# Zeros and key blocks moved to DMA, masks and expert output biases accumulated in PSUM, and a new order of steps

## The edit

- GpSimd no longer clears `va`, `vb`, and the second half of `kd` and `kdr`: SyncE copies a tile of zeros into `va`, `vb` and `kd` by DMA.
- The key blocks of all pairs and slices but the first go to `kd` by four DMAs each, issued on SyncE in a new step `keys`; `kdr` is made by one multiplication with a mask of its own rows.
- The mask rows are added in PSUM by a second matmul (`ident` x `maskrows`), so that the key's second half is one VectorE instruction, not two; `kall` has two buffers.
- The step `bias2` is gone; the output biases are added in PSUM inside the shared expert's `down`.
- `place` on VectorE is split into `place`, `owners` and `slotgates`; its PSUM bank is released after the first; the mask matrices have a step of their own, in two halves.
- The six quads of batches 0 and 1 come ahead of the shared expert's items of batches 0 to 2; the shared expert of batch 3 is last.
- Every time in the order table is new.

```diff
-    ITEMS = [("dense", 0, b) for b in range(DENSE)]
-    ITEMS += [("quad", k, q) for k in range(len(SORTED)) for q in range(QUADS[k])]
-    ITEMS += [("dense", pos, DENSE) for pos in range(NE)]
+    ITEMS = [("quad", 0, q) for q in range(QUADS[0])]
+    ITEMS += [("dense", 0, b) for b in range(DENSE)]
+    ITEMS += [("quad", 1, q) for q in range(QUADS[1])]
+    ITEMS += [("dense", pos, DENSE) for pos in (*range(1, NE), 0)]
...
+            zero(va[:, :, :, :].rearrange("p b h r -> p (b h r)"), values_zeroed)
+            zero(vb[:, :, :, :, :].rearrange("p b s g r -> p (b s g r)"), values_zeroed)
+            zero(kd[:, 2:4, :, :, :].rearrange("p b s g k -> p (b s g k)").bitcast(f32), keys_zeroed)
...
+                if name == "keys":
+                    n = b * SL + s
+                    if n > 0:
+                        sp.wait_ge(kall_ready, n + 1)
+                        if b == 1:
+                            sp.wait_ge(keys_zeroed, 16)
+                        for g in range(G):
+                            part = slice(g * R, (g + 1) * R)
+                            sp.dma_start(kd[part, 2 * b:2 * b + 2, s, g, :], kall[part, n % 2, :, :]).then_inc(keys_sent[n], 16)
...
-                    pool.memset(kdr[:, 2:4, :, :, :].bitcast(f32), 0.0)
-                    pool.memset(kd[:, 2:4, :, :, :].bitcast(f32), 0.0).then_inc(keys_zeroed, 1)
-                    pool.memset(va[:, :, :, :], 0.0)
-                    after(pool.memset(vb[:, :, :, :, :], 0.0))
+                    pool.wait_ge(values_zeroed, 32)
...
-                    after(nc.vector.scalar_tensor_tensor(krest[:, :, :], maskrows[:, 2 * b:2 * b + 2, :], cols[:, SL + i:SL + i + 1],
-                                                         khalf[:, n % 2, :, :], ALU.add, ALU.subtract))
-                    nc.vector.tensor_tensor(kall[:, :, :], shared(step)[:, 0:2 * KP].rearrange("p (b k) -> p b k", b=2),
-                                            krest[:, :, :], ALU.add).then_inc(kall_ready, 1)
+                    nc.vector.scalar_tensor_tensor(now, shared(step)[:, 0:2 * KP].rearrange("p (b k) -> p b k", b=2),
+                                                   cols[:, SL + i:SL + i + 1], khalf[:, n % 2, :, :], ALU.add, ALU.subtract).then_inc(kall_ready, 1)
...
-                    for g in range(G):
-                        part = slice(g * R, (g + 1) * R)
-                        nc.vector.tensor_copy(kdr[part, 2 * b:2 * b + 2, i, g, :], kall[part, :, KA:KP])
-                        last = nc.vector.tensor_copy(kd[part, 2 * b:2 * b + 2, i, g, :], kall[part, :, :])
-                    last.then_inc(kd_ready, 1)
+                    nc.vector.tensor_tensor(kdr[:, 2 * b:2 * b + 2, i, :, :], now[:, :, KA:KP].unsqueeze(2).broadcast_to([128, 2, G, KR]),
+                                            ownrows[:, :].unsqueeze(1).unsqueeze(3).broadcast_to([128, 2, G, KR]),
+                                            ALU.mult).then_inc(kd_ready, 1)
...
-                elif name == "bias2":
-                    xr = xb[:, b * T:(b + 1) * T, :]
-                    nc.vector.tensor_tensor(xr, shared(step).rearrange("p (t d) -> p t d", d=D), xr, ALU.add).then_inc(acc_ready, 1)
...
+                    if biased:
+                        mm(to, gateT[:, g, at], b2[:, :], start=True, stop=False)
...
-                    mm(shared(step)[:, 0:2 * KP], wkS[:, i, :, :], ctxT[:, 2 * b:2 * b + 2, :], start=True, stop=True)\
+                    mm(shared(step)[:, 0:2 * KP], wkS[:, i, :, :], ctxT[:, 2 * b:2 * b + 2, :], start=True, stop=False)
+                    pe.wait_ge(maskrows_ready, b + 1)
+                    mm(shared(step)[:, 0:2 * KP], ident[:, :], maskrows[:, 2 * b:2 * b + 2, :], start=False, stop=True)\
                         .then_inc(shared_full, 1)
```

More of the change, by code:

```diff
@@ L18 @@
         "at": ((0, 0),),
-        "PE": (-37.16,),
-        "ACT": (-37.17,),
+        "PE": (-40.87,),
+        "ACT": (-41.4607,),
     },
@@ L23 @@
         "at": ((0, 0),),
-        "PE": (-34.5,),
-        "ACT": (-33.7,),
+        "PE": (-40.2701,),
+        "ACT": (-29.7753,),
     },
@@ L28 @@
         "at": ((0, 0),),
-        "PE": (-26.19,),
-        "DVE": (-29.87,),
+        "PE": (-25.3613,),
+        "DVE": (-28.1458,),
     },
@@ L33 @@
         "at": ((0, 0),),
-        "DVE": (-32.61,),
+        "DVE": (-30.9718,),
+    },
+    "maskmat": {
+        "at": ((0, 0), (1, 0)),
+        "DVE": (-29.4517, -1.5497),
     },
@@ L37 @@
         "at": ((0, 0), (1, 0)),
-        "PE": (-25.24, 3.37),
-        "DVE": (-25.44, 3.17),
+        "PE": (-24.557, 4.3583),
+        "DVE": (-25.7368, 4.9842),
     },
@@ L42 @@
         "at": ((0, 0),),
-        "PE": (-2.0,),
-        "DVE": (-1.08,),
+        "PE": (-3.5498,),
+        "DVE": (-6.6851,),
     },
@@ L47 @@
         "at": ((0, 0),),
-        "PE": (-1.02,),
-        "DVE": (-0.68,),
+        "PE": (-1.2811,),
+        "DVE": (-1.7465,),
     },
@@ L52 @@
         "at": ((0, 0),),
-        "PE": (-0.14,),
-        "DVE": (0.31,),
+        "PE": (-0.009,),
+        "DVE": (-1.367,),
     },
@@ L57 @@
         "at": ((0, 0),),
-        "PE": (16.22,),
-        "DVE": (18.36,),
+        "PE": (15.4105,),
+        "DVE": (16.389,),
     },
@@ L62 @@
         "at": ((0, 0),),
-        "DVE": (6.05,),
+        "DVE": (4.0973,),
     },
@@ L66 @@
         "at": ((0, 0), (1, 0)),
-        "ACT": (31.96, 36.1),
+        "ACT": (31.5523, 35.9509),
     },
@@ L70 @@
         "at": ((0, 0),),
-        "ACT": (-30.88,),
+        "ACT": (-32.6817,),
     },
@@ L74 @@
         "at": ((0, 0),),
-        "DVE": (-39.74,),
+        "DVE": (-30.0785,),
     },
@@ L78 @@
         "at": ((0, 0),),
-        "DVE": (-29.42,),
+        "DVE": (-28.6515,),
     },
@@ L82 @@
         "at": ((3, 0),),
-        "DVE": (86.43,),
+        "DVE": (84.7087,),
     },
@@ L86 @@
         "at": ((0, 0),),
-        "ACT": (-14.75,),
+        "ACT": (-7.8556,),
     },
@@ L90 @@
         "at": ((0, 0), (1, 0)),
-        "PE": (64.18, 81.33),
+        "PE": (76.165, 82.3777),
     },
@@ L94 @@
         "at": ((0, 0), (1, 0)),
-        "PE": (55.03, 75.69),
-        "DVE": (55.16, 74.15),
+        "PE": (54.1414, 77.038),
+        "DVE": (54.3225, 71.9263),
+    },
+    "owners": {
+        "at": ((0, 0), (1, 0)),
+        "DVE": (62.7089, 73.5168),
+    },
+    "slotgates": {
+        "at": ((0, 0), (1, 0)),
+        "DVE": (61.8291, 75.6277),
     },
@@ L99 @@
         "at": ((0, 0), (1, 0)),
-        "POOL": (58.54, 75.87),
+        "POOL": (60.7191, 82.9237),
     },
@@ L103 @@
         "at": ((0, 0), (1, 0)),
-        "SP": (74.77, 81.04),
+        "SP": (64.3549, 75.4198),
     },
@@ L107 @@
         "at": ((0, 0), (1, 0), (2, 0)),
-        "POOL": (97.12, 98.26, 98.53),
+        "POOL": (107.1756, 111.5921, 111.6606),
     },
@@ L111 @@
         "at": ((0, 0), (1, 0), (2, 0)),
-        "DVE": (100.64, 107.09, 110.68),
+        "DVE": (100.9867, 108.7156, 112.4302),
     },
@@ L134 @@
         "at": ((0, 0), (0, 1), (0, 2), (0, 3), (1, 0), (1, 1), (1, 2), (1, 3)),
-        "PE": (-9.49, -4.21, -0.43, 1.4, 7.28, 13.36, 15.4, 20.09),
-        "ACT": (-8.82, -3.54, -0.4, 1.84, 6.79, 13.71, 15.41, 20.56),
-        "DVE": (-8.62, -3.55, 0.28, 2.63, 9.48, 14.19, 15.72, 19.39),
+        "PE": (-13.2163, -4.5469, 0.0484, 1.5892, 7.2807, 13.7931, 15.3152, 20.8671),
+        "ACT": (-12.2234, -4.7325, -2.2332, -0.346, 5.807, 12.7528, 16.9554, 21.4786),
+        "DVE": (-13.9359, -6.9631, -0.6012, 4.3455, 9.7693, 15.2854, 15.8584, 20.1741),
+        "SP": (-1.7037, 0.7313, 6.0067, 7.5718, 17.8272, 17.8932, 27.4585, 34.15),
     },
@@ L140 @@
         "at": ((0, 0), (1, 0), (2, 0), (3, 0)),
-        "DVE": (-44.51, 0.08, 10.99, 36.01),
-        "POOL": (-34.09, -32.04, -31.21, 42.63),
+        "DVE": (-46.5313, -1.596, 18.7624, 34.002),
+        "POOL": (-29.8485, 20.9032, 21.6162, 40.7115),
     },
@@ L145 @@
         "at": ((0, 0), (1, 0), (2, 0), (3, 0)),
-        "PE": (-24.56, 5.38, 22.17, 43.23),
-        "ACT": (-23.92, 5.15, 23.11, 44.6),
+        "PE": (-22.6209, 4.6194, 23.01, 44.5949),
+        "ACT": (-22.1302, 2.8037, 24.1351, 44.558),
     },
@@ L150 @@
         "at": ((0, 0), (1, 0), (2, 0), (3, 0)),
-        "POOL": (24.31, 32.37, 32.41, 34.75),
+        "POOL": (21.8906, 29.8077, 38.0469, 40.5434),
     },
@@ L154 @@
         "at": ((0, 0), (1, 0), (2, 0), (3, 0)),
-        "PE": (22.84, 42.6, 64.33, 84.46),
-        "ACT": (23.95, 42.57, 63.99, 83.13),
+        "PE": (22.3263, 42.6, 64.2984, 82.6205),
+        "ACT": (23.2789, 42.751, 64.7568, 84.4128),
     },
@@ L159 @@
         "at": ((0, 0), (1, 0), (2, 0), (3, 0)),
-        "PE": (24.96, 43.19, 64.35, 84.97),
-        "DVE": (26.12, 43.25, 64.71, 84.96),
+        "PE": (24.96, 44.2579, 64.9874, 84.3378),
+        "DVE": (26.0645, 46.1286, 65.0413, 83.7496),
     },
@@ L164 @@
         "at": ((0, 0), (1, 0), (2, 0), (3, 0)),
-        "DVE": (26.12, 47.28, 65.21, 85.38),
```

(110 more changed lines are left out.)

77 lines of the change are left out of this document (40 added, 37 removed).

## The computation

```python
# attention: x, ctx -> x
Q, K, V = heads(layernorm(x) @ Wq + bq), heads(ctx @ Wk + bk), heads(ctx @ Wv + bv)
sc = where(mean(abs(ctx), -1) > 0.8, Q @ K.T / sqrt(8), -inf)
x = x + (nan_to_num(softmax(sc)) @ V) @ Wo + bo
# experts: top 2 of 8, and the shared one
flat = layernorm(x)
weights = top2(softmax(flat @ router_w + router_b))
shared = gelu(flat @ sw1 + sb1) @ sw2 + sb2
h1 = gelu(einsum('td,edh->teh', flat, rw1) + rb1)
x = x + shared + einsum('ted,te->td', h1 @ rw2 + rb2, weights)
```

## The kernel as it stood

| | before |
|---|---|
| median of 3 runs | 278.7 us (278.59 to 280.71) |
| the profiled execution's own time | 279.22 us |
| its span | 277.5 us |
| busy PE, DVE, ACT, POOL | 218.4, 207.9, 144.8, 114.5 us |
| the chain that ended last, by engine | PE 28%, DVE 23%, POOL 20%, issue 13%, ACT 8%, DMA 5% |
| the 1 MB load of expert weights | 5.4 us from issue to landing |
| the product with the output biases: add on DVE, one batch | 0.68 us |
| key half on DVE (`kall`), one pair and slice | 0.50 us |
| scatter of sorted rows, 24 transfers issued by POOL | 23.7 us |
| gather of expert outputs, 24 transfers issued by POOL | 30.9 us |

### Its profile

One profiled execution on the slowest core, in us unless ns is written; L12 is line 12 of the kernel. 1 busy time (PEld: TensorE's weight loads), 2 busy tenths in 40 slices (PEclk: granted clock), 3 DMA queues, 4 the chain that ended last, 5 costly groups with the idle time before them and its releaser, 6 DMA issues.

```text
span 277.5 us, 5273 instructions
## 1 busy us (share of the span) xinstructions
PE 218.4 (79%) x1572; PEld 128.5 (46%) x1572; DVE 207.9 (75%) x610; ACT 144.8 (52%) x289; POOL 114.5 (41%) x154
## 2 busy tenths in 40 slices
PE   2467879875889678889587876999998699979580
PEld 1333634322244333354234333356886678857480
DVE  6958998899797497775998842645988294879664
ACT  2241133653366579847535314769655836679420
POOL 5680310029000703666217789100272004888770
PEclk9996589999799999999997979999999799999865
DMA  6100007494000000000001115500012932541312
GB/s 186 39 0 1 7 6 226 118 258 125 2 1 1 1 4 1 2 1 2 0 3 48 57 50 111 117 0 2 5 50 75 191 107 59 160 116 32 86 43 82
DMA packets 30523, 16.47 MB, mean 59 GB/s; under 512 B 12316, under 2 KB 29217, under 8 KB 30497
## 3 DMA queue, kind: packets, MB, share of 16 engines
q1 hardware_dynamic: 28657, 12.86, 18.1%
q0 software_dynamic: 1536, 3.15, 4.0%
q10 hardware_dynamic: 304, 0.13, 0.2%
HBM read 5.58 MB, written 7.86 MB: 48 GB/s over the span
## 4 chain that ended last, share of the span: by engine, by line
PE 28%; DVE 23%; POOL 20%; issue 13%; ACT 8%; DMA 5%; POOLq 1%; DVEq 0%; SPq 0%; ACTq 0%
POOL kd L636 10%; POOL xg L626 8%; PE banks L1279 6%; DVE mx L969 5%; PE banks L1109 3%; PE banks L1262 3%; PE banks L1248 3%; PE banks L1240 2%; PE banks L1272 2%; ACT pr L781 2%; DVE kdr L932 2%; DMA w<-xg 2%; DVE xn L954 2%; ACT w L792 1%; DVE krest L923 1%
## 5 line engine op out<-in xcount | busy, mean ns | idle before, releaser
L969 DVE TENSOR_REDUCE mx<-banks 128x2 f32<-128x308 f32 x128 | 54.5, 472 | 7.6 <-PE banks L1248 7.2
L781 ACT ACTIVATE pr<-banks 128x512 f32<-128x512 f32 x80 | 45.5, 588 | 13.0 <-PE banks L1262 12.6
L1248 PE MATMUL banks<-kd,qs 128*128 128x308 f16 x128 | 35.1, 307 | 13.6 <-DVE mx L969 11.4
L592 POOL TENSOR_TENSOR rstd<-varp,powc 128x4 f32<-128x4 f32 x8 | 8.5, 1059 | 89.3 <-DVE varp L829 89.3
L636 POOL DMA_INDIRECT kd<-yg,slot x24 | 30.9, 1287 | 22.7 <-DMA yg<-pr 15.7
L1183 PE MATMUL banks<-w2h,hh 128*128 128x128 f16 (+1 forms) x176 | 35.1, 230 | 5.2 <-DVE hl L840 5.2
L1184 PE MATMUL banks<-w2l,hh 128*128 128x128 f16 (+1 forms) x176 | 35.1, 230 | 0.0
L1185 PE MATMUL banks<-w2h,hl 128*128 128x128 f16 (+1 forms) x176 | 35.1, 230 | 0.0
L626 POOL DMA_INDIRECT xg<-setup,slot x24 | 23.7, 987 | 15.1 <-DVE slot L1050 8.2
L1248 PEld LDWEIGHTS banks<-kd,qs 128*128 128x128 f16 x128 | 12.5, 99 | 35.9 <-issue 27.0
L840 DVE TENSOR_TENSOR hl<-w,hh 128x1024 f16<-128x1024 f32 x22 | 26.9, 1221 | 2.6 <-ACT hh L726 2.3
(11 more groups left out here) (224 smaller groups left out, 482.8 us busy)
## 6 DMA issues: line engine op xcount, KB each, us to landing
yg<-pr SPq DMA_DIRECT2D x10, 256.0 KB, 2.6
xg<-zeros SPq DMA_DIRECT2D x1, 1536.0 KB, 7.0
xs<-in_x SPq DMA_DIRECT2D x4, 256.0 KB, 3.7
w<-in_L_ffn_rw SPq DMA_DIRECT2D x1, 1024.0 KB, 5.4
xg<-zeros SPq DMA_DIRECT2D x1, 1024.0 KB, 10.8
out_x<-xb SPq DMA_DIRECT2D x4, 256.0 KB, 2.2
xg<-setup,slot POOLq DMA_INDIRECT x24, 2.2
kd<-yg,slot POOLq DMA_INDIRECT x24, 3.1
```

The lines of the kernel that those rows point to most:

```text
L781: act.activation(pr[:, k % PR, :], banks[:, SCOREB + k % 2, :], ACT.Exp, scale=SCALE).then_inc(exp_done, 1)
L969: nc.vector.tensor_reduce(mx[:, s, 2 * c:2 * c + 2, t], banks[:, n % MAXBANKS, 0:2 * KEYS].rearrange("p (g k) -> p g k", k=KEYS), axis=AX. ...
L1248: mm(banks[:, n % MAXBANKS, 0:2 * KEYS], qs[:, b % 2, s, t * 128:(t + 1) * 128], kd[:, b, s, 2 * c:2 * c + 2, 0:KEYS], start=True, stop=Tr ...
```

## A guess before measuring

The prediction took GpSimd's gathers to bound the end and VectorE the attention part; 278.7 - 6 (end) - 5 (attention part) + 1 (TensorE) = 268.7 us, taken as 268, between 260 and 278.

## Timing with the edit

Faster: a run takes 5.9% less time than it did.

| | before | after |
|---|---|---|
| median | 279.44 us (278.59 to 280.71) | 263.59 us (261.17 to 264.94) |
| ratio | | 0.941, 95% interval 0.935 to 0.947 |
| span of the profiled execution | 277.5 us | 262.6 us |
| last sums of the attention part taken | 185.8 us | 174.7 us |
| from there to the end | 91.7 us | 87.9 us |

What follows compares the result with a forecast made beforehand.

Steps and rivals of the forecast that it cites:

- 6 us less at the end: End of the kernel: with quads ahead of three dense items, gathers start earlier and TensorE's last item sets the end; about 6 us less.
- 5 us less in the attention part: Attention part: of some 12 us of VectorE time freed, the kernel's other waits let through perhaps 5 us.
- 1 us lost on TensorE: Attention part: eight more matmuls of half a microsecond, 4 us, where TensorE isn't full; 1 us lost.
- some 12 us of VectorE's time freed: Attention part: 4.5 us from key-step halves, most of 5.5 us of block copies, 2.7 us from four bias additions.
- The forecast's 5.5 us for the block copies: Key steps: block copies alone are 2% of the chain, 5.5 us, most of which VectorE loses.
- off the path: GpSimd's clearing work: it goes too, but was claimed off the path, with no gain counted.
- The strongest rival: SyncE's queue: key blocks behind 2 MB of weights, maxima steps wait 3 to 6 us, about 284 us; slower over 1%: 0.13.
- three items, 11 us, earlier: Last stage: the sixteen gathers of batches 0 and 1 start about three items, some 11 us, earlier.
- those of batch 2 would hide: Last stage: the eight gathers of batch 2 have nine dense items to hide behind.
- TensorE's last item would set the end: Kernel's end: TensorE's last item near 268 us, its addition of 1.04 us, and the store.

## Afterwards

### Why the prediction was right in its direction and range, and wrong in its parts

The forecast was 268 us, from 260 to 278; 263.6 us were measured. It summed 6 us less at the end, 5 us less in the attention part, and 1 us lost on TensorE. By the last sums of the attention part as a mark, 3.8 us were won at the end and 11.1 us in the attention part. The net gain ahead of the mark was forecast 7 us too small, the one behind it 2 us too large. The two errors go opposite ways, so that the total lay in the range is in part luck.

**Main cause.** The 15.9 us come from three things that work together: less work for VectorE and GpSimd in the attention part, an order of its steps fitted to what is left, and quads first with the last stage's new order. By the mark most of it falls to the attention part, whose last sums are taken at 174.7 us instead of 185.8. With the key steps put back on VectorE and the clears on GpSimd the kernel took 269.5 us, 6.3 us more by the ratios, and lost 8.1 of those 11.1 us. With the old order of the attention part it took 271.3 us, 7.7 us more, and lost 9.1 of the 11.1. With the old sequence of items and the last stage's old order it took 275.4 to 277.3 us, 12 to 13 us more. These prices add up to more than the whole gain, so no one of them is "the" cause, and the gain cannot be shared out among them. In the attention part neither half works alone: the freed work keeps 2.0 us in the old order, and the old work in the new order took 287.0 us against 280.7 for the kernel before. How the remaining 3.0 of the 11.1 us divide between the bias step, the split of the block assignment and the mask step is not known; putting the bias step back was tried only with the old sequence of items, where it moved the last sums 5.1 us back (179.3 to 184.4 us).

**The step that failed: 5 us in the attention part, with no term for the order.** The forecast counted some 12 us of VectorE's time freed, let 5 us of it through, and gave the new order of all steps nothing. The time freed was 16.3 us: the key steps went from 23.1 to 9.5 us of VectorE and the bias additions from 2.7 us to none. (The forecast's 5.5 us for the block copies was the share of the chain that the copies into `kdr` had; all block copies were busy for 14.8 us.) The discount for waits was not the mistake: the key steps put back alone cost 3.5 us of the whole kernel. What was missing was the order, 7.7 us of the whole kernel when taken away. And a cost was named as off the path that was on it: GpSimd's clears. While they ran, four normalising instructions of VectorE took 4.31 us instead of 1.11, ahead of the first query. The Trainium skill ("SBUF — State Buffer", section "Who interferes with whom") says of VectorE and GpSimd that "only the shared port pair causes contention, and it's an exclusive lock". The trace agrees: the four instructions end at 14.80 us, just behind the second long memset (14.66 us), and put back alone the clears made them 4.41 us long. The price in the whole kernel was small: 264.6 us with the clears put back alone, some 1.3 us more, which is inside the noise.

**Key blocks through SyncE's queue.** The strongest rival was that they would stall behind 2 MB of expert weights. They did not cost what was feared: TensorE waited for a key transfer 1.6 us in all, twice, although the blocks of slice 3 were issued only at 41.65 us, behind the weights. The kernel with the blocks copied by VectorE again, and none by DMA, was 3.5 us slower, not faster.

**The extra matmuls.** One microsecond was set down for eight mask matmuls, and nothing for the biases. A tile of a shared expert's second product now takes 0.85 us with its bias matmul (from 204.06 to 204.91 us of the trace), of which the six f16 matmuls are 0.4 us, so four items carry some 7 us of bias work. Before, the same biases took 4.6 us of TensorE, in a step of their own and three times of four ahead of the last sums; now all of it stands in the last stage, three items of four before 230 us, where TensorE is full. Taking the biases out again in the old item sequence moved the first gather from 56 to 44.5 us behind the last sums (the 56 with a reduced clock), but gave it back in the attention part: 276.2 us against 275.4 to 277.3.

**The end: six microseconds.** The forecast said that the sixteen gathers of batches 0 and 1 would start three items, 11 us, earlier, that those of batch 2 would hide, and that TensorE's last item would set the end. Measured from the last sums, the sixth quad was ready 15.0 us earlier, but the first gather moved only from 46.0 to 41.3 us, 4.7 us. SyncE had the sixth quad at 203.15 us but was held in four transposes of batch 2 until 208.43 us. TensorE's last matmul ended at 253.8 us, and yet the gathers were again the last thing that VectorE waited for (5.19 us). With the transposes behind the sends the first gather came at 206.5 us, the wait was 1.44 us, and the kernel took 260.8 us, 2.7 us less. So quads first was right, and the path that it opened led through a queue that the forecast had left out at this place. (It also read the end of before a little early: TensorE's last matmul ended at 269.6 us, not at 267 or 268, and the last gather at 269.7, not 268.5.) The size of the term was about right even so. In four kernels that differ from the new one only ahead of the last stage (the key steps put back, the clears put back, both, the old order of the attention part) the time from the last sums to the end was 85.8 to 86.2 us against 91.7 before, 5.5 to 5.9 us less; in the new kernel's own profile it was 87.9 us, and what made these 2 us is not known. So six microseconds were nearly won, but not by the path that was forecast: in all of these kernels VectorE still waited for the gathers, and TensorE did not set the end.

**Quads first in the new kernel.** Put back, the old sequence and order of the last stage took 275.4 to 277.3 us, some 12 to 13 us more. That this is not 3.8 us, as between the two original kernels, has several causes that were not parted: the gathers start later, the items with biases stand ahead of the quads, the last sums came 4.6 us later in its profile, and TensorE's clock fell to 0.50 to 0.67 in the stretch of the first items in the two profiles of that sequence with the biases in PSUM.

### What to carry to other kernels

Where every engine runs a fixed order, price freed time together with the order: the same work was worth 2 us of the attention part in the old order and 11 in a fitted one (7.7 us of the whole kernel lay between them), and a new order on the old work cost 6 us. When a change moves a producer ahead, follow its result through the queue that carries it away: six quads were ready 15 us earlier (measured from the last sums), and about 10 us of it were lost because an in-order queue had four transposes ahead of their sends. Before you share a gain out among edits, take each one away: here the prices add up to more than the gain. Clearing buffers by DMA took 3.2 us off VectorE's path at the start, but only about 1 us, inside the noise, off the kernel.

### What the runs showed of the hardware

- Four f32 `tensor_scalar` instructions of 128x128 on VectorE took 1.11 us alone and 4.31 and 4.41 us beside GpSimd memsets of about 2 us each.
- A VectorE copy of 32x64 f16 took 0.235 us on average, one of 32x320 f16 0.229 us: five times the elements, no more time. One multiplication of 128x256 did the work of four small copies in 0.47 us.
- A DMA transpose of 512 rows occupied SyncE's queue for 1.2 to 2.2 us in the new kernel, a plain 256 KB send for 0.4 to 1.0 us.
- In the two profiles of the old item sequence with the biases in PSUM TensorE was granted 0.65 and 0.67 of its clock (180 to 200 us), and 0.50 and 0.63 (190 to 210 us), so it ran at 1.2 of 2.4 GHz for most of those stretches. In the 10 us from 170 us it had been busy 9.1 and 9.0. The f16 matmuls there took 0.31 us instead of 0.22. With quads first the clock stayed at 1.00 from 170 to 240 us, TensorE busy 8.6 of the same 10 us. The sequence alone does not make the difference: with the old sequence and the biases in a step of their own the clock was 1.00 from 170 to 250 us, and TensorE busy 9.0 of the same 10 us. These are single profiles, and the cause stays open.
